# A one-core attention and gated-MLP layer: TensorE's branch turned over, a third gate bank, a new order before the first step, and matmuls that nobody reads

## The chip, the core and the metric

The kernel runs on one core of a Trainium2 chip. The time is the device time of one execution in microseconds; three runs of the kernel before are shown. TensorE (PE) multiplies, with its weight loads shown as PEld; VectorE (DVE), ScalarE (ACT) and GpSimd (POOL) work on tiles; SyncE (SP) issues the transfers.

## The reference, cut to what matters

One transformer layer on `x` of 8 batches x 1024 tokens x 128 channels:

```
latent = ln(x) @ W_basis.T                              # rank 64
scores = latent @ latent.T / 8, causal; att = softmax(scores)
x = x + ln((att @ (ln(x) @ W_v.T + b_v)) @ W_o.T + b_o)
h = silu(ln(x) @ w1.T * s1) * (ln(x) @ w2.T * s2)       # 512 wide, weights -1, 0, 1
h = gelu(h @ h1.T * s); h = gelu(h @ h2.T * s)
x = x + ln(h @ w3.T * s)
```

## The kernel before, in words

The program has two parts on every engine: attention, batch after batch (8 batches, written out), and the MLP in 16 steps of 512 tokens (steps 0 to 2 written out, steps 3 to 15 in a loop on TensorE). Engines are tied by semaphores only; the order on each engine is written by hand, so an instruction that waits holds all behind it on its engine.

**Attention.** Per batch: ACT normalises eight tiles of 128 tokens, TensorE turns them (`transpose_x`), `latents` multiplies by the basis, ACT rounds the latents to a high part (`round_lat`) and VectorE takes the rest (`lo_lat`). A first sweep of scores (`max_scores`, 12 chunks) only serves the rows' maxima: VectorE takes each chunk's maximum (`take_max`) and joins them (`join_max`), and `lay_max` (batches 0 and 7) or a transfer brings them into the operand. A second sweep (`scores`, 12 chunks of two passes) goes through ACT's exponential; POOL masks the diagonal chunks (`causal`); `attend` (plain f32, two passes) sums values; `project` applies the output weight. `step(b)` on TensorE (line 1276) mixes batch b's second sweep with batch b + 1's first one; `prep_step(b)` on VectorE (line 868) goes with it. Batch 0's first half stands ahead of the steps (lines 1336 to 1370).

`centre_output` on VectorE (line 794) makes the centred output weight that `project` needs. Layernorm 1 of batch b + 2 or b + 3 is made during step b: `ln1_stats` and `ln1_variance` on VectorE, a power on POOL (`rstd1`), the bias on VectorE (`ln1_scale`, line 774: `ln_bias` from `ln_mean` and `ln_rstd`), then ACT. In step 0 POOL's queue is: `rstd1(2)`, two copies of high latents (`copy_hm`), two chunks of low weights (`lo_weights`), four masks.

`keep_clock(n)` (line 1184) is n products of two 128x128 identities into a bank that nobody reads; seven stand at the start.

**MLP.** The weights -1, 0, 1 have no low part, but other weights could: the kernel takes the maximum of all low parts into a flag, TensorE loads it into a register (line 1414) and chooses between two complete versions of the MLP, `mlp(True)` with a third pass per product and `mlp(False)` without (line 1564). With these inputs the second runs. A step is: `up` for chunks 0 and 1 (gate and up products into `ps_g` and `ps_u`, two banks each, chunk c in bank c % 2), `down` of two steps before, `up` for chunks 2 and 3, then `hidden3` of the step before and `hidden2`, 64 passes. ACT's `silu` reads `ps_g`, VectorE's `gate_h1` reads `ps_u` and signals `gated`. `up` of chunk 2 or 3 waits for `gated` before it reuses the banks:

```
if c >= 2:
    pe.wait_ge(gated, KC * g + c - 1)
product(ps_g[:, c % 2, :], ...)
product(ps_u[:, c % 2, :], ...)
```

`ps_t` is a bank for transposed tiles; it is used in steps 0 and 1 and after the loop. `first` marks step 0, `second` step 1.

Of the kernel before, what the change touches and what calls it, by code (L numbers as in the profile page):

```python
# [8 lines left out]
I32 = mybir.dt.int32  # L9
# [11 lines left out]
def layer_kernel(nc, x, w_basis_dup_t, w_v, w_o_t, b_v, b_o, w_mlp_t, s_mlp, s_down, out):  # L21
# [45 lines left out]
    with ExitStack() as ctx:  # L67
# [18 lines left out]
        lo_flag = sb("lo_flag", [1, 1], I32)  # L86
# [73 lines left out]
        with ExitStack() as two:  # L160
            ps = lambda name, shape: two.enter_context(nc.psum_tensor(name, shape, F32))
            ps_t = ps("ps_t", [P, GT, P])
            ps_y = ps("ps_y", [P, GT, P])
            ps_g = ps("ps_g", [P, 2, BANK])
            ps_u = ps("ps_u", [P, 2, BANK])
            ps_h = ps("ps_h", [P, 2, BANK])

# [219 lines left out]
        def _(pool):  # L387
# [75 lines left out]
            for b in range(B):  # L463
# [44 lines left out]
        def _(act):  # L508
# [128 lines left out]
            def silu(g, c):  # L637
                act.wait_ge(g_done, KC * g + c + 1)
                act.activation(gate[:, c % 2, :], ps_g[:, c % 2, :], ACT.Silu,  # L639
                               scale=scales[:, 0, c:c + 1]).then_inc(gate_ready, 1)  # L640
# [34 lines left out]
            def mlp_step(g, has_t=True, has_3=True, has_y=True, first=False, second=False, first_y=False):  # L675


                silu(g, 0)
                silu(g, 1)
# [76 lines left out]
        def _(v):  # L756
# [113 lines left out]
            def prep_step(b):  # L870
# [7 lines left out]
                if b == 0:  # L878
                    ln1_variance(2, ln1_stats(2, 1))
                elif b + 2 < B:  # L880
                    ln1_scale(b + 2)
# [209 lines left out]
            take_max(0, 8, 9, 10, 11)  # L1091
            join_max(0)
            centre_output()
            ln1_stats(2, 0)
            for b in range(B - 1):
                prep_step(b)
# [8 lines left out]
            v.tensor_scalar(lo_flag[:], ps_prep[0:1, 1, 0:1], 0.0, None,  # L1105
                            ALU.is_gt).then_inc(flag_step, 1)
# [71 lines left out]
        def _(pe):  # L1178
# [5 lines left out]
            def keep_clock(n):  # L1184


                for _ in range(n):
                    pe.matmul(ps_s[:, 0, 0:P], ident[:], ident[:], start=True, stop=True)
# [87 lines left out]
            def step(b):  # L1276

                n = b + 1
                latents(n, 0)
                latents(n, 1)  # L1280
                if b > 0:
                    scores(b, 0)
# [16 lines left out]
                max_scores(n, 2)  # L1299
                attend(b, 4)  # L1300
                max_scores(n, 3)
                scores(b, 6)
# [33 lines left out]
            keep_clock(7)  # L1336
# [11 lines left out]
            pe.wait_ge(consts_ready, 1)  # L1348
            scores(0, 0)
# [64 lines left out]
            any_lo = pe.value_load(lo_flag[0:1, 0:1], min_val=0, max_val=1)  # L1414
# [98 lines left out]
            def mlp_step(g, general, has_3=True, has_y=True, first=False, second=False, first_y=False):  # L1513
# [5 lines left out]
                up(g, 0, general)  # L1519
                up(g, 1, general)  # L1520
# [12 lines left out]
                up(g, 2, general)  # L1533
                up(g, 3, general)
# [69 lines left out]
```

## Time and profile before

| | |
|---|---|
| runs, median (lowest, highest) | 514.84 us (514.52, 514.88) |
| profiled execution: its own time; its span | 517.11 us; 515.4 us |
| busy: PE, PEld | 494.7 us (96%), 382.0 us |
| busy: DVE, ACT, POOL | 424.1, 411.9, 142.9 us |
| mean granted clock of TensorE | 0.986 |

The span is the time from the first to the last instruction, the profiled execution's own time what the device took with what lies around it. A row of a group gives the line, engine, operation and tiles (out<-in). A matmul in f32 is two passes and shows as two instructions. "Idle before" is time in which the engine stood, with what ended it; "issue" means that no semaphore explains it. PEclk is TensorE's granted clock: 1.00 is 2.4 GHz, 0.50 is 1.2 GHz. The chain follows the end of the program back from releaser to releaser. Weight loads overlap with products, and starts of products can be some tenths of a microsecond ahead of their modelled work.

### The profile page before, as it was taken

To read this page: it belongs to the slowest core of one execution; us is meant where nothing else is said; L and a number is where in the kernel's file an instruction comes from. 1 tells how busy PE (TensorE), PEld (TensorE's weight loads), DVE (VectorE), ACT (ScalarE), POOL (GpSimd) and SP (SyncE) were. 2 spreads that over 40 slices of the span, in tenths; PEclk is the share of its full clock that TensorE was granted. 3 is DMA by queue.
4 is the path that set the end of the run, shared out by engine and by line. 5 is a ranking of instruction groups with operands and counts; after the bars stand their busy time and mean duration, and the time that the engine had idled before them with its cause. 6 is when DMAs were issued, how large, how long until landed. Compare 5 with 4: busy or idle time off the path is not lost.

```text
span 515.4 us, 7649 instructions
## 1 busy us (share of the span) xinstructions
PE 494.7 (96%) x2208; PEld 382.0 (74%) x2208; DVE 424.1 (82%) x1232; ACT 411.9 (80%) x725; POOL 142.9 (28%) x160
## 2 busy tenths in 40 slices
PE   5889999999999899999999999999999999999995
PEld 4646767676677477888888888888888888888884
DVE  5798899999986378887797797987977977977767
ACT  4657787787765489889899898898898998988973
POOL 5342554464463102001212312312222123122021
PEclk9889999999999899999999999999999999999998
DMA  6740000000000000111302302212123023021012
GB/s 171 272 124 1 2 0 2 1 2 0 1 2 1 3 1 2 41 56 33 97 20 81 102 20 81 77 46 81 46 65 93 20 81 102 20 81 62 20 43 61
DMA packets 37354, 25.95 MB, mean 50 GB/s; under 512 B 1825, under 2 KB 32466, under 8 KB 37330
## 3 DMA queue, kind: packets, MB, share of 16 engines
q1 hardware_dynamic: 37330, 25.66, 15.9%
q8 instruction: 11, 0.18, 0.2%
q14 instruction: 13, 0.11, 0.1%
HBM read 14.36 MB, written 11.27 MB: 50 GB/s over the span
## 4 chain that ended last, share of the span: by engine, by line
PE 88%; DVE 5%; ACT 3%; issue 2%; DMA 1%; POOL 1%; SPq 0%; POOLq 0%; DVEq 0%
PE ps_h L1425 43%; PE ps_yt L1259 11%; PE ps_g L1425 6%; PE ps_u L1425 6%; PE ps_y L1425 5%; PE ps_max L1216 3%; PE ps_s L1241 3%; PE ps_s L1243 3%; PE ps_prep L1199 3%; PE ps_prep L1272 2%; PE ps_prep L1194 1%; DVE lat_l L811 1%; PE ps_max L1272 1%; DVE lat_hl L808 1%; ACT xa L513 1%
## 5 line engine op out<-in xcount | busy, mean ns | idle before, releaser
L1425 PE MATMUL ps_h<-h_hi,w_hi 128*128 128x512 f32 (+1 forms) x520 | 198.3, 384 | 0.0
L1425 PE MATMUL ps_h<-h_lo,w_hi 128*128 128x512 f32 (+1 forms) x520 | 197.8, 383 | 0.0
L1425 PEld LDWEIGHTS ps_h<-h_hi,w_hi 128*128 128x128 f32 x520 | 97.7, 188 | 19.4 <-ACT h_full L650 0.2
L1425 PEld LDWEIGHTS ps_h<-h_lo,w_hi 128*128 128x128 f32 x520 | 97.7, 188 | 19.2
L446 POOL TENSOR_TENSOR ln_rstd<-ln_var,minus_half 128x8 f32<-128x8 f32 (+2 forms) x20 | 28.1, 1407 | 183.9 <-DVE ln_var L273 183.9
L973 DVE SCALAR_TENSOR_TENSOR h_full<-ps_u,scales,gate 128x512 f32<-128x512 f32 x64 | 46.4, 746 | 37.6 <-ACT gate L639 37.6
L1259 PE MATMUL ps_yt<-probs,xa 128*128 128x512 f32 (+1 forms) x192 | 76.3, 501 | 0.6 <-POOL probs L435 0.6
L532 ACT ACTIVATE probs<-ps_s 128x512 f32<-128x512 f32 (+1 forms) x96 | 45.4, 493 | 25.4 <-PE ps_s L1243 24.6
L650 ACT ACTIVATE h_full<-ps_h,scales 128x512 f32<-128x512 f32 x64 | 44.1, 690 | 22.3 <-PE ps_h L1425 11.0
L984 DVE TENSOR_TENSOR h_lo<-h_full,h_hi 128x512 fp32r<-128x512 f32 x64 | 46.0, 735 | 17.0 <-ACT h_hi L655 16.9
L490 POOL TENSOR_TENSOR x_sb<-x_sb,y_ln 128x512 f32 (+1 forms) x13 | 33.6, 2586 | 81.1 <-DVE y_ln L1003 81.1
L1216 PE MATMUL ps_max<-lat_hh 128*128 128x512 f32 (+2 forms) x96 | 46.7, 501 | 3.3 <-DVE row_max L819 2.6
L661 ACT ACTIVATE h_full<-ps_h,scales 128x512 f32<-128x512 f32 x60 | 41.4, 689 | 6.1 <-DVE h_lo L989 5.7
L989 DVE TENSOR_TENSOR h_lo<-h_full,h_hi 128x512 fp32r<-128x512 f32 x60 | 41.1, 686 | 4.4 <-ACT h_hi L666 3.5
L979 DVE TENSOR_TENSOR h_lo<-h_full,h_hi 128x512 fp32r<-128x512 f32 x64 | 42.5, 684 | 1.1 <-ACT h_hi L644 1.1
L1241 PE MATMUL ps_s<-lat_hl,lat_hh 128*128 128x512 f32 (+1 forms) x96 | 42.0, 440 | 1.4 <-DVE lat_l L811 0.9
L1259 PEld LDWEIGHTS ps_yt<-probs,xa 128*128 128x128 f32 x192 | 34.9, 195 | 10.8 <-issue 4.5
L639 ACT ACTIVATE gate<-ps_g,scales 128x512 f32<-128x512 f32 x64 | 42.4, 688 | 0.6 <-PE ps_g L1425 0.3
L655 ACT CAST h_hi<-h_full 128x512 fp32r<-128x512 f32 x64 | 39.7, 621 | 1.5
L435 POOL TENSOR_SCALAR_AFFINE_SELECT probs<-probs 128x128 f32<-128x128 f32 x64 | 20.2, 325 | 65.5 <-ACT probs L532 64.9
L644 ACT CAST h_hi<-h_full 128x512 fp32r<-128x512 f32 x64 | 38.0, 618 | 0.2 <-DVE h_full L973 0.2
L666 ACT CAST h_hi<-h_full 128x512 fp32r<-128x512 f32 x60 | 37.1, 620 | 1.0
(136 smaller groups left out, 928.3 us busy)
## 6 DMA issues: line engine op xcount, KB each, us to landing
out_dram<-x_sb SPq DMA_DIRECT2D x15, 256.0 KB, 2.3
x_sb<-x_dram SPq DMA_DIRECT2D x7, 512.0 KB, 3.8
y_rows<-y_blocks SPq DMA_DIRECT2D x14, 256.0 KB, 2.0
y_tok<-y_rows SPq DMA_DIRECT2D x14, 256.0 KB, 2.8
x_rows<-x_blocks SPq DMA_DIRECT2D x13, 256.0 KB, 2.0
xt_raw<-x_rows SPq DMA_DIRECT2D x13, 256.0 KB, 3.1
w_raw<-w_mlp_t_dram SPq DMA_DIRECT2D x1, 2816.0 KB, 12.2
x_sb<-x_dram SPq DMA_DIRECT2D x2, 256.0 KB, 3.2
```

The lines of the kernel that those rows point to most:

```text
L532: act.activation(probs[:, at:at + end - q], ps_s[:, n % 2, 0:end - q], ACT.Exp, scale=SCALE).then_inc(probs_ready, 1)
L639: act.activation(gate[:, c % 2, :], ps_g[:, c % 2, :], ACT.Silu, scale=scales[:, 0, c:c + 1]).then_inc(gate_ready, 1)
L650: act.activation(h2_full[:, c % 2, :], ps_h[:, c % 2, :], ACT.Gelu, scale=scales[:, 2, c:c + 1]).then_inc(h2_act, 1)
L661: act.activation(h3_full[:, c % 2, :], ps_h[:, c % 2, :], ACT.Gelu, scale=scales[:, 3, c:c + 1]).then_inc(h3_act, 1)
L973: v.scalar_tensor_tensor(out=h1_full[:, c, :], in0=ps_u[:, c % 2, :], scalar=scales[:, 1, c:c + 1], in1=gate[:, c % 2, :], op0=ALU.mult, o ...
L979: v.tensor_tensor(h1_lo[:, c, :], h1_full[:, c, :], h1_hi[:, c, :].bitcast(F32), ALU.subtract).then_inc(h1_ready, 1)
L984: v.tensor_tensor(h2_lo[:, c, :], h2_full[:, c % 2, :], h2_hi[:, c, :].bitcast(F32), ALU.subtract).then_inc(h2_ready, 1)
L989: v.tensor_tensor(h3_lo[:, c, :], h3_full[:, c % 2, :], h3_hi[:, c, :].bitcast(F32), ALU.subtract).then_inc(h3_ready, 1)
L1216: pe.matmul(ps_max[:, n % 2, 0:width], lat_hh[p][:, t * P:(t + 1) * P], lat_hh[p][:, k:k + width], start=True, stop=True).then_inc(max_sco ...
L1241: pe.matmul(ps_s[:, n % 2, 0:end - q], lat_hh[p][:, k], lat_hl[p][:, q:end], start=True, stop=False)
L1259: ins = pe.matmul(ps_yt[:, h, q - h * BANK:end - h * BANK], xn[b % 3][:, j, :], probs[:, at:at + end - q], start=(j == 0), stop=stop)
L1425: ins = pe.matmul(bank, w[:, chunk, cols], h[:, k, :], start=(k == 0 and n == 0), stop=(k == len(weights) - 1 and n == len(passes) - 1))
```

## The change

1. **Branch.** The flag is turned over (`no_lo`, 1 where the maximum is zero), and TensorE's `If` takes `mlp(False)`; `mlp(True)` stands under `Else`.
2. **Third gate bank.** From step 2 on, chunk 2's gate product goes to `ps_t` without a wait, and the wait for `gated` stands ahead of its up product. Chunk 3 uses bank 0 of `ps_g`.
3. **`down`** waits once for all four `h3_ready` instead of once per chunk.
4. **Order up to the first step.** On VectorE `centre_output` moves up between two maxima, and batch 2's statistics and variance stand ahead of step 0. On TensorE the latents of batch 1 stand ahead of step 0, around `lay_max`; in step 0 score 6 moves ahead of maxima 2 and 3. POOL waits for batch 2's bias (`ln1_ready`) behind `rstd1(2)`.
5. **Products that nobody reads.** 6 ahead of score 0, 8 ahead of maximum 11 of batch 0, 10 ahead of attend 4.

```
@@ POOL, step 0
                 else:
                     rstd1(2)
+                    pool.wait_ge(ln1_ready, ln1_nth(2))
...
                 if b + 1 < B:
                     copy_hm(b + 1, 0)
@@ ACT
+        G_BANKS = (ps_g[:, 0, :], ps_g[:, 1, :], ps_t[:].rearrange("p t c -> p (t c)"), ps_g[:, 0, :])
+        def g_bank(c, three):
+            return G_BANKS[c] if three else ps_g[:, c % 2, :]
...
-            def silu(g, c):
+            def silu(g, c, three):
                 act.wait_ge(g_done, KC * g + c + 1)
-                act.activation(gate[:, c % 2, :], ps_g[:, c % 2, :], ACT.Silu,
+                act.activation(gate[:, c % 2, :], g_bank(c, three), ACT.Silu,
@@ VectorE, prep_step, ahead of the steps, and the flag
-                if b == 0:
-                    ln1_variance(2, ln1_stats(2, 1))
-                elif b + 2 < B:
+                if 0 < b < B - 2:
                     ln1_scale(b + 2)
...
-            take_max(0, 8, 9, 10, 11)
+            take_max(0, 8)
+            centre_output()
+            take_max(0, 9, 10, 11)
             join_max(0)
-            centre_output()
             ln1_stats(2, 0)
+            ln1_variance(2, ln1_stats(2, 1))
...
-                            ALU.is_gt).then_inc(flag_step, 1)
+                            ALU.is_equal).then_inc(flag_step, 1)
@@ TensorE
-                latents(n, 0)
-                latents(n, 1)
                 if b > 0:
+                    latents(n, 0)
+                    latents(n, 1)
...
                 scores(b, 5)
-                max_scores(n, 2)
-                attend(b, 4)
-                max_scores(n, 3)
-                scores(b, 6)
+                if b == 0:
+                    keep_clock(10, ps_yt[:, 1, :])
+                    attend(b, 4)
+                    scores(b, 6)
+                    max_scores(n, 2, 3)
+                else:
+                    max_scores(n, 2)
+                    attend(b, 4)
+                    max_scores(n, 3)
+                    scores(b, 6)
...
             pe.wait_ge(consts_ready, 1)
+            keep_clock(6, ps_s[:, 0, :])
             scores(0, 0)
...
             attend(0, 3)
+            keep_clock(8, ps_s[:, 1, :])
             max_scores(0, 11)
             pe.wait_ge(lo_ready, 2)
             transpose_x(1, 1)
+            latents(1, 0)
             pe.wait_ge(max_joined, 1)
             lay_max(0, 1, ps_max)
+            latents(1, 1)
...
-            def up(g, c, general):
+            def up(g, c, general, three):
...
-                if c >= 2:
+                if c == 3 or c == 2 and not three:
                     pe.wait_ge(gated, KC * g + c - 1)
-                product(ps_g[:, c % 2, :], [(W1, columns(c))], xt_hi, xt_lo, general).then_inc(g_done, 1)
+                product(g_bank(c, three), [(W1, columns(c))], xt_hi, xt_lo, general).then_inc(g_done, 1)
+                if c == 2 and three:
+                    pe.wait_ge(gated, KC * g + 1)
                 product(ps_u[:, c % 2, :], [(W2, columns(c))], xt_hi, xt_lo, general).then_inc(u_done, 1)
...
+                pe.wait_ge(h3_ready, KC * (g + 1))
                 product(ps_y[:].rearrange("p t n -> p (t n)"), [(W3, columns(k)) for k in range(KC)],
-                        h3_hi, h3_lo, general, h3_ready, KC * g).then_inc(y_done, 1)
...
+                three = not (first or second)
...
-            with pe.If(any_lo):
+            with pe.If(none_lo):
+                mlp(False)
+            with pe.Else():
                 mlp(True)
-            with pe.Else():
-                mlp(False)
```

How the change moves instructions, at three places. First TensorE from batch 0's `lay_max` to score 6 of step 0; `ps_max` is the bank of the first sweep, `ps_s` of the second, `ps_yt` of the attends. Before:

```order
L1222 MATMUL ps_max<-ident,row_max 1x128 x4
L1199 MATMUL ps_prep<-xt,w_basis_x 128x512 x2
L1241 MATMUL ps_s<-lat_hl,lat_hh 128x512
L1243 MATMUL ps_s<-lat_hm,lat_l 128x512
L1216 MATMUL ps_max<-lat_hh 128x128
L1216 MATMUL ps_max<-lat_hh 128x256
L1241 MATMUL ps_s<-lat_hl,lat_hh 128x512
L1243 MATMUL ps_s<-lat_hm,lat_l 128x512
L1216 MATMUL ps_max<-lat_hh 128x384
L1259 MATMUL ps_yt<-probs,xa 128x512
L1216 MATMUL ps_max<-lat_hh 128x512
L1241 MATMUL ps_s<-lat_hl,lat_hh 128x512
```

And now:

```order
L1207 MATMUL ps_prep<-xt,w_basis_x 128x512
L1230 MATMUL ps_max<-ident,row_max 1x128 x4
L1207 MATMUL ps_prep<-xt,w_basis_x 128x512
L1249 MATMUL ps_s<-lat_hl,lat_hh 128x512
L1251 MATMUL ps_s<-lat_hm,lat_l 128x512
L1224 MATMUL ps_max<-lat_hh 128x128
L1224 MATMUL ps_max<-lat_hh 128x256
L1249 MATMUL ps_s<-lat_hl,lat_hh 128x512
L1251 MATMUL ps_s<-lat_hm,lat_l 128x512
L1196 MATMUL ps_yt<-ident 128x128 x10
L1267 MATMUL ps_yt<-probs,xa 128x512
L1249 MATMUL ps_s<-lat_hl,lat_hh 128x512
```

The two latents have left the step and stand around the four small transposes of `lay_max`, ten products of identities follow score 5, and score 6 comes right behind attend 4, ahead of the maxima that stood around it.

VectorE from batch 0's last maximum to batch 1's low latents, before:

```order
L819 ISA max_junk,row_max<-ps_max,mask_own 128x512
L819 ISA row_max 128x1
L829 TENSOR_TENSOR row_max<-row_max 128x4
L797 TENSOR_TENSOR w_x<-ps_yt,b_o_pad 128x128
L798 TENSOR_REDUCE w_mean<-w_x 128x1
L799 TENSOR_SCALAR w_mean<-w_mean 128x1
L800 COPY w_x<-ident 128x1
L801 TENSOR_SCALAR w_x<-w_x,w_mean 128x128
L765 BN_STATS bn<-x_sb 128x6 x4
L808 TENSOR_TENSOR lat_hl<-ps_prep,lat_hh 64x512
```

And now:

```order
L828 ISA max_junk,row_max<-ps_max,mask_own 128x512
L828 ISA row_max 128x1
L838 TENSOR_TENSOR row_max<-row_max 128x4
L774 BN_STATS bn<-x_sb 128x6 x8
L273 TENSOR_TENSOR ln_mean<-bn 128x8
L274 TENSOR_TENSOR ln_t<-bn 128x8
L275 TENSOR_SCALAR ln_mean<-ln_mean 128x8
L276 SCALAR_TENSOR_TENSOR ln_var<-bn 128x8
L278 SCALAR_TENSOR_TENSOR ln_t<-ln_t 128x8
L279 SCALAR_TENSOR_TENSOR ln_var<-ln_var,ln_t 128x8
L817 TENSOR_TENSOR lat_hl<-ps_prep,lat_hh 64x512
```

The five instructions of `centre_output` (`w_x`, `w_mean`) have left this place, three maxima up; the other half of batch 2's statistics has joined the first, and the variance (`ln_mean` to `ln_var`) follows at once.

TensorE at the branch, before:

```order
L1259 MATMUL ps_yt<-probs,xa 128x384
L1414 TENSOR_LOAD lo_flag
L1414 ISA x2
L1564 COMPARE_AND_BRANCH
L1425 MATMUL ps_g<-xt_hi,w_hi 128x512
L1425 MATMUL ps_g<-xt_lo,w_hi 128x512
L1425 MATMUL ps_g<-xt_hi,w_lo 128x512
```

And now:

```order
L1267 MATMUL ps_yt<-probs,xa 128x384
L1434 TENSOR_LOAD no_lo
L1434 ISA x2
L1589 COMPARE_AND_BRANCH
L1445 MATMUL ps_g<-xt_hi,w_hi 128x512
L1445 MATMUL ps_g<-xt_lo,w_hi 128x512
L1445 MATMUL ps_u<-xt_hi,w_hi 128x512
```

Behind the compare stood the version with `w_lo`, and the other one 618 rows further on (row 1053 of that list against row 435); now the version without it follows directly.

## Rows read from the trace of the kernel before

**Rows 1.** Windows: us; busy PE, PEld, DVE, ACT, POOL; PEclk, DMA share, GB/s.
```profile
17.00:18.00 1.00, 1.00 (x5) 1.00 (x4) 0.00 (x0) 0.96 (x3) 0.29 (x1) 0.50 1.05 393
...
31.00:32.00 1.00, 1.00 (x4) 0.67 (x2) 0.96 (x7) 0.00 (x0) 0.45 (x1) 0.50 0.99 300
...
178.00:179.00 1.00, 1.00 (x4) 0.81 (x3) 0.00 (x0) 0.99 (x2) 0.00 (x0) 0.50 0.00 0
46.00:174.00 128.00, 127.29 (x585) 87.22 (x584) 110.71 (x413) 90.77 (x209) 62.02 (x90) 1.00 0.01 1
```

**Rows 2.** Timeline of PE, 5 to 46 us: start, us, operation, [idle before <-releaser].
```profile
5.54 3.19 PE L1188 MATMUL ps_s<-ident 128*128 128x128 f32 x14
...
16.07 0.47 PE L1241 MATMUL ps_s<-lat_hl,lat_hh 128*128 128x512 f32 x1 [0.85 <-DVE lat_l L811]
...
24.80 1.88 PE L1199 MATMUL ps_prep<-xt,w_basis_x 128*128 128x512 f32 x4
...
29.55 0.44 PE L1216 MATMUL ps_max<-lat_hh 128*128 128x384 f32 x1 [1.70 <-DVE row_max L819]
...
41.30 1.12 PE L1259 MATMUL ps_yt<-probs,xa 128*128 128x512 f32 x2 [0.64 <-POOL probs L435]
...
45.13 2.02 PE L1199 MATMUL ps_prep<-xt,w_basis_x 128*128 128x512 f32 x4
```

**Rows 3.** The chain that ended last: start us, us, what (xcount merged).
```profile
33.73 2.72 DVE ln_bias L778
...
47.96 0.89 PE ps_max L1272 x8
...
54.63 0.86 PE ps_yt L1259 x2
...
198.28 14.53 PE ps_h L1425 x64
```

**Rows 4.** Timeline of DVE and of POOL, 31 to 38 us.
```profile
31.86 0.69 DVE L819 CUSTOM_DVE_ANT_0 max_junk<-ps_max,mask_own 128x512 bf16<-128x512 f32 x1
...
33.16 2.03 POOL L426 TENSOR_TENSOR lat_hm<-lat_hh,ones 64x512 fp32r<-64x512 f32 x2
...
33.64 2.79 DVE L778 SCALAR_TENSOR_TENSOR ln_bias<-ln_mean,ln_rstd 128x8 f32<-128x8 f32 x1
...
35.15 2.49 POOL L452 TENSOR_TENSOR w_lo<-w_raw,w_hi 128x512 fp32r<-128x512 f32 x2
```

**Rows 5.** All bias instructions by their line: ns min/median/max, first and last start us.
```profile
L778 DVE SCALAR_TENSOR_TENSOR ln_bias<-ln_mean,ln_rstd x9: 148/165/2795, 7.0 to 129.1; 128x8 f32<-128x8 f32 x7, 128x4 f32<-128x4 f32 x2
```

**Rows 6.** TensorE's own sequencer (PEldq) by line: flag, jump, the loop's jump, last drain.
```profile
L1414 PEldq SEQ_ASSERT  x1: 32/32/32, 172.4 to 172.4; - x1
...
L1564 PEldq COMPARE_BRANCH  x1: 3881/3881/3881, 172.5 to 172.5; - x1
...
L1547 PEldq COMPARE_BRANCH  x13: 76/208/235, 250.5 to 493.2; - x13
...
L67 PEldq DRAIN  x1: 487/487/487, 509.9 to 509.9; - x1
```

**Rows 7.** Timeline of PE and DVE behind the branch.
```profile
176.56 0.47 PE L1425 MATMUL ps_g<-xt_hi,w_hi 128*128 128x512 f32 x1 [2.18 <-issue]
...
179.59 1.41 DVE L973 SCALAR_TENSOR_TENSOR h_full<-ps_u,scales,gate 128x512 f32<-128x512 f32 x2 [8.41 <-ACT gate L639]
...
181.53 0.48 PE L1425 MATMUL ps_g<-xt_hi,w_hi 128*128 128x512 f32 x1
```

**Rows 8.** Timeline of PE and PEld in MLP steps 2 and 4.
```profile
216.13 0.39 PE L1425 MATMUL ps_y<-h_lo,w_hi 128*128 128x512 f32 x1
...
216.38 0.19 PEld L1425 LDWEIGHTS ps_g<-xt_hi,w_hi 128*128 128x128 f32 x1 [0.28 <-DVE h_full L973]
...
216.72 0.40 PE L1425 MATMUL ps_g<-xt_lo,w_hi 128*128 128x512 f32 x1
...
253.12 0.40 PE L1425 MATMUL ps_g<-xt_hi,w_hi 128*128 128x512 f32 x1
```

More of the change, by code:

```diff
@@ L85, in layer_kernel @@
         lo_parts = sb("lo_parts", [P, B - 1])
-        lo_flag = sb("lo_flag", [1, 1], I32)
+        no_lo = sb("no_lo", [1, 1], I32)
         bn = sb("bn", [P, NT, 6])
@@ L675, in mlp_step @@
             def mlp_step(g, has_t=True, has_3=True, has_y=True, first=False, second=False, first_y=False):
-                silu(g, 0)
-                silu(g, 1)
+                three = not (first or second)
+                silu(g, 0, three)
+                silu(g, 1, three)
                 if first:
@@ L686, in mlp_step @@
                 hi_h1(g, 0)
-                silu(g, 2)
+                silu(g, 2, three)
                 hi_h1(g, 1)
-                silu(g, 3)
+                silu(g, 3, three)
                 if first:
@@ L1104, in _ @@
             v.wait_ge(flag_step, 2)
-            v.tensor_scalar(lo_flag[:], ps_prep[0:1, 1, 0:1], 0.0, None,
-                            ALU.is_gt).then_inc(flag_step, 1)
+            v.tensor_scalar(no_lo[:], ps_prep[0:1, 1, 0:1], 0.0, None,
+                            ALU.is_equal).then_inc(flag_step, 1)
             add_x1(B - 2)
@@ L1182, in _, with keep_clock @@
             pe.matmul(ps_yt[:, 0, 0:P], fold[:], w_basis[:], start=True, stop=True).then_inc(basis_done, 1)
-            def keep_clock(n):
+            def keep_clock(n, bank):
                 for _ in range(n):
-                    pe.matmul(ps_s[:, 0, 0:P], ident[:], ident[:], start=True, stop=True)
+                    pe.matmul(bank[:, 0:P], ident[:], ident[:], start=True, stop=True)
             def transpose_x(b, h):
@@ L1334, in step @@
                     lay_max(n, 1, ps_max)
-            keep_clock(7)
+            keep_clock(7, ps_s[:, 0, :])
             pe.wait_ge(xn_dve_ready, 1)
@@ L1413, in _ @@
             pe.wait_ge(flag_step, 3)
-            any_lo = pe.value_load(lo_flag[0:1, 0:1], min_val=0, max_val=1)
+            none_lo = pe.value_load(no_lo[0:1, 0:1], min_val=0, max_val=1)
             def product(bank, weights, hi, lo, general, ready=None, before=0):
@@ L1481, in down @@
                     pe.wait_ge(o_ready, NG * B)
+                pe.wait_ge(h3_ready, KC * (g + 1))
                 product(ps_y[:].rearrange("p t n -> p (t n)"), [(W3, columns(k)) for k in range(KC)],
-                        h3_hi, h3_lo, general, h3_ready, KC * g).then_inc(y_done, 1)
+                        h3_hi, h3_lo, general).then_inc(y_done, 1)
             def last_h3(h, c, general):
@@ L1518, in mlp_step @@
                     pe.wait_ge(probs_ready, NCH * B)
-                up(g, 0, general)
-                up(g, 1, general)
+                three = not (first or second)
+                up(g, 0, general, three)
+                up(g, 1, general, three)
                 if first:
@@ L1532, in mlp_step @@
                     down(g - 2, general, first_y)
-                up(g, 2, general)
-                up(g, 3, general)
+                up(g, 2, general, three)
+                up(g, 3, general, three)
                 if second:
```

## The prediction

> **What bounds the kernel now.** I read the mean busy time of a long stretch first, then TensorE's granted clock by the microsecond, then TensorE's timeline where either is low, and last the chain of waits there. From 46 to 174 us TensorE is busy 127.29 of 128 us at clock 1.00 [rows 1]: in that stretch nothing but less TensorE work would help, and whatever reaches it earlier ends earlier by as much. The MLP steps are dense too: 64 passes follow one another in 14.53 us, 0.227 each [rows 3]. What can be gained lies in three places: the start up to 45 us, the hole at 174 us, and one small stall in each MLP step.
>
> In the start TensorE's rows show an idle of 0.85 us at 16 us and one of 1.70 us at 29.5 us [rows 2], and the clock reads 0.50 shortly behind each [rows 1]: 1.2 instead of 2.4 GHz. In the second such stretch VectorE, too, loses time: the 128x8 bias instruction of batch 2, whose shortest takes 148 ns, takes 2795 ns [rows 5]. It runs while POOL makes copies and low weights [rows 4], and the chain goes through it [rows 3]. At 174 us the conditional jump of TensorE takes 3881 ns [rows 6]; 2.18 us pass after the last product in the queue [rows 7], and behind the hole the clock is 0.50 again [rows 1].
>
> The sum is made against the profiled execution (517.11 us, span 515.4); the median of the runs is 514.84, 2.3 us lower. The same saving is taken off both.
>
> **First term, the start.** At the full level a pass over 512 columns takes 0.23 us (so a score of two passes 0.46, and fewer columns in proportion), an attend of 512 columns in plain f32 0.86, and eight 129-wide passes 0.89 [rows 3]. A product that nobody reads is two passes over 128 columns, so about 2 x 0.111 = 0.22 us; 24 of them are 5.3 us of added TensorE work. At the low level the price doubles: the 14 passes at 5.54 us took 3.19 us, 0.228 each [rows 2].
>
> *Up to step 0's first score.* After the maximum at 14.95 us TensorE now does: 14 idle products 3.1, scores 0 to 3 1.2, the weight product 0.2, maxima 1.3, attends 2.2, eight transposes 0.9, two latents 1.9 (1.88 in [rows 2]), four small transposes 0.4: 11.1 us. I add 0.45 us of waits (ACT's normalised tiles at 20.3 us, and maxima that wait for VectorE, which now centres the output between them, 1.1 us that it did later before). That gives 26.5 us. Before, the latents that opened step 0 ended at 24.80 + 1.88 = 26.7 us [rows 2]. So the full clock pays for the added products, and no more. VectorE now makes batch 2's variance before the step (1.7 us more there), and comes to the second half of the low latents at 30.0 instead of 29.2 us; ten idle products cover that.
>
> *Step 0.* Score 4, two maxima, score 5 (1.1 us), ten idle products (2.2), attend 4 (0.86) and score 6 (0.46) put the third maximum at 31.1 us; before it stood at 29.55 [rows 2]. VectorE then takes three maxima of up to 0.69 us each [rows 4], and the bias instruction ends at about 33.6 us. Before it ended at 33.64 + 2.79 = 36.43 [rows 4]. The new wait holds POOL's copies and low weights (2.03 + 2.49 us [rows 4]) until then, so nothing of POOL runs beside it. Queued behind that wait are also the four masks of step 0's second half: POOL is free at 38.1 us, and the first mask is wanted at 38.7. That cover is thin, 0.6 us; each 0.1 us beyond it is paid. Who else waits (the scores of step 1, the reduction of low weights) comes later than 40 us.
>
> From the bias on, ACT's chain (copy, normalisations, exponentials) and POOL's mask lead to attend 8. It took 41.30 - 36.43 = 4.87 us before [rows 2, 4]. Now it starts when the first projection has been copied, at 34.2 us (attend 5 ends at 33.2, the projection at 33.8). Attend 8 comes at 39.1 us instead of 41.30: **2.2 us earlier**. TensorE's own work would be there at 38.2. Everything from attend 8 to step 1 (45.13, [rows 2]) is the same order as before, and the dense stretch carries the 2.2 us on.
>
> Bounds: with no wait of TensorE at all, 11.1 + 14.9 us of products from 14.95 us end at 41.0 instead of 45.13: a gain of 4.2. If the clock falls twice as before, about 1.7 us each time (the stretch from 30.3 to 33.7 us ran at half the pace [rows 1]), the term is 2.2 - 3.4 = -1.2. I take 2.2, as it is built from rows at the full level.
>
> What VectorE's bias instruction would cost without the new wait is where row and rule differ. The row shows 2.79 us: it stood through the end of both POOL copies (35.2 us) and began only when the first low-weight instruction ended, near 36.4 [rows 4]. The Trainium skill ("SBUF — State Buffer", Who interferes with whom) says that a VectorE instruction with two SBUF inputs blocks until the GpSimd instruction that reads SBUF has finished. By that the instruction would have been through after the first copy, near 34.2 us, and the term would be near nothing instead of 2.2. No sum here uses that; the row's 36.43 stands.
>
> **Second term, the branch.** The path that runs now follows the compare directly, and the general one lies behind it. The first MLP product then follows the last attend at 174.4 us instead of 176.56 [rows 7]: 2.16 us. Behind it, TensorE needed 4.97 us at the low level from the first product to gate chunk 2 (176.56 to 181.53 [rows 7]). At the full level its work there is 8 x 0.233 + 0.65 + 0.44 + 0.45 = 3.4 us, but it must wait for VectorE's first gate product, which began 3.03 us after the first product [rows 7] (ACT's table load and Silu lie in between) and takes 0.7: 3.8 us. So 4.97 - 3.80 = 1.17 us more. **Sum 3.3 us.** The waits that come up in step 0 of the MLP (about 0.25 to 0.35 us each, four of them) are ACT's and VectorE's pace, the same as before. Bounds: 2.16 if the low level comes anyway, 3.73 if TensorE's work decides.
>
> At the end of the program TensorE has to jump over the general path. Its last drain begins at 509.9 us and takes 0.49 [rows 6], and the span ends at 515.4; 3.9 us fit, so I cost it at nothing. What hides it is VectorE's last layernorm and the last store.
>
> **Third term, the third gate bank.** In steps 2 to 15 (14 steps) the gate product of chunk 2 no longer waits for VectorE's first gate product. Its weight load waited 0.28 us for that; on TensorE the loss is the spacing: 216.13 to 216.72 is 0.59 us for two passes [rows 8] that take 0.233 each elsewhere in that part, so 0.12 us a step. 14 x 0.12 = **1.65 us**. The wait now stands one product later, 0.47 us, when the gate product is done. Bounds 0 to 1.7.
>
> **The rest at nothing.** The w3 product waits once for four semaphores instead of one by one: the passes of the third hidden layer it needs were done a step before. The flag's other comparison is the same instruction. The centring that moves up is the same five instructions.
>
> Sum: 2.2 + 3.3 + 1.65 = 7.15 us: 517.11 becomes 509.96 in a profiled execution, and 514.84 becomes **507.7 us**.
>
> **The rivals.**
> *A: the idle products don't hold the clock, or a new hole opens where ACT or VectorE is late.* For: 24 products are a lot of work in front of waits of 0.85 and 1.70 us [rows 2] and a third between them. Against: the passes at 5.54 us stand before a stretch at the full level. One to two falls cost 1.7 to 3.4 us: 509.4 to 511.1.
> *B: the hole at 174 us stays, as the jump isn't what takes the time.* For: the wait and the load of the flag stand before it too. Against: their last row stands at 172.4 us, the jump at 172.5, and the jump alone is 3881 ns [rows 6]. Price 3.3: 511.0.
> *C: the wait for the gate only moves on.* Price 1.65: 509.3.
> *D, slower: the MLP loop's jump back becomes as dear as this one.* The whole path moves to another place in the program. Now the loop's 13 jumps take 76 to 235 ns and come 2.6 us ahead of the next step's first product (250.5 against 253.12 [rows 6, 8]). At 3.88 us each they would show by 3.88 - 0.2 - 2.6 = 1.1 us, 12 times: 13 us, 520.6 us. It decides from 2.8 us a jump. Against: the loop is as long as before, but for three register instructions, and it ran from one place 13 times. The Trainium skill ("Runtime: NRT & Kernel Launch", Instruction fetch mechanics) says that a taken branch whose target is outside a window of two pages has to fetch it; by that the loop is safe only where its start and end share that window, which no row shows for the new place.
>
> **How the numbers follow.** The forecast's chance is 0.62, A 0.15, C 0.10, B 0.08, D 0.05. All but D are faster by more than 0.2% (1.0 us, about what a measurement can tell here). I keep 0.02 for no change and give 0.93 to faster. The best bounds give 4.2 + 3.7 + 1.7 = 9.6, hence 505.2; A and B at full price reach 511.1. The range 505.0 to 511.0 leaves out D and the joint cases.
>
> **What the profile would show.** Right: no clock below 1.00 before the last stretch; the bias instruction at 0.15 us near 33.6; attend 8 of batch 0 near 39 us; no hole before the first MLP product; the weight load of chunk 2 without a wait. Wrong: a clock of 0.50 between 16 and 45 us, a long jump in front of the MLP or in its loop, or POOL's masks holding attend 8.

## The result, and the profile after

The kernel after takes **510.5 us** (median of 5, 509.6 to 511.8) against 514.84 before (median of 5 beside it): a ratio of 0.9925, with a 95% interval of 0.9903 to 0.9947. That is 4.3 us faster, inside the range of 505.0 to 511.0; the forecast was 507.7 us, or 7.15 us less. Its profiled execution took 510.5 us, span 508.8, so it stands at the median, while the one of before stood 2.3 us above its own. Profile against profile the gain is 515.4 - 508.8 = 6.6 us.

Windows of after, columns as in [rows 1], the same stretches:

```profile
17.00:18.00 1.00, 1.00 (x7) 0.88 (x6) 0.20 (x2) 0.49 (x1) 0.00 (x0) 1.00 1.05 385
31.00:32.00 1.00, 1.00 (x6) 0.68 (x4) 0.01 (x2) 0.16 (x1) 0.00 (x0) 1.00 0.63 190
46.00:174.00 128.00, 127.28 (x587) 87.65 (x586) 109.39 (x412) 90.12 (x208) 61.99 (x90) 1.00 0.01 1
178.00:179.00 1.00, 1.00 (x6) 0.79 (x5) 0.93 (x2) 1.00 (x3) 0.00 (x0) 1.00 0.00 0
```

The clock is 1.00 in the three places where [rows 1] show 0.50, and stays there until the last stretch (from 504 us). TensorE's timeline in the start (L1196 are the idle products, two passes each):

```profile
14.43 0.47 PE L1224 MATMUL ps_max<-lat_hh 128*128 128x512 f32 x1 [0.35 <-DVE row_max L828]
...
15.45 1.55 PE L1196 MATMUL ps_s<-ident 128*128 128x128 f32 x12
16.75 0.48 PE L1249 MATMUL ps_s<-lat_hl,lat_hh 128*128 128x512 f32 x1
...
22.10 1.95 PE L1196 MATMUL ps_s<-ident 128*128 128x128 f32 x16
23.81 0.48 PE L1224 MATMUL ps_max<-lat_hh 128*128 128x512 f32 x1
...
28.26 2.40 PE L1196 MATMUL ps_yt<-ident 128*128 128x128 f32 x20
...
32.91 0.47 PE L1224 MATMUL ps_max<-lat_hh 128*128 128x512 f32 x1 [0.51 <-DVE row_max L828]
...
39.92 1.13 PE L1267 MATMUL ps_yt<-probs,xa 128*128 128x512 f32 x2 [0.69 <-POOL probs L441]
...
43.76 2.02 PE L1207 MATMUL ps_prep<-xt,w_basis_x 128*128 128x512 f32 x4
```

The waits of 0.85 and 1.70 us [rows 2] are gone, and products stand in their place. Attend 8 comes at 39.92 us instead of 41.30 and step 1 at 43.76 instead of 45.13. VectorE and POOL, timeline:

```profile
34.02 0.16 DVE L787 SCALAR_TENSOR_TENSOR ln_bias<-ln_mean,ln_rstd 128x8 f32<-128x8 f32 x1
...
34.26 2.03 POOL L432 TENSOR_TENSOR lat_hm<-lat_hh,ones 64x512 fp32r<-64x512 f32 x2 [4.92 <-DVE ln_bias L787]
36.25 2.51 POOL L458 TENSOR_TENSOR w_lo<-w_raw,w_hi 128x512 fp32r<-128x512 f32 x2
```

The bias instruction takes 0.16 us instead of 2.79 [rows 4]; POOL waited 4.92 us for it. TensorE's sequencer, by line:

```profile
L1589 PEldq COMPARE_BRANCH  x2: 89/2020/3951, 171.2 to 503.3; - x2
...
L1571 PEldq COMPARE_BRANCH  x13: 76/208/245, 245.3 to 486.6; - x13
```

The compare falls through in 89 ns; the long jump (3951 ns) now stands at the end, from 503.3 to 507.2, within the span of 508.8 us. The loop's jump costs what it did [rows 6]. TensorE behind the branch, and (the last four rows) at gate chunk 2 of an MLP step:

```profile
172.58 0.69 PE L1445 MATMUL ps_g<-xt_hi,w_hi 128*128 128x512 f32 x1
...
176.57 0.50 PE L1445 MATMUL ps_g<-xt_hi,w_hi 128*128 128x512 f32 x1
...
211.18 0.39 PE L1445 MATMUL ps_y<-h_lo,w_hi 128*128 128x512 f32 x1
211.19 0.19 PEld L1445 LDWEIGHTS ps_t<-xt_hi,w_hi 128*128 128x128 f32 x1
211.41 0.40 PE L1445 MATMUL ps_t<-xt_hi,w_hi 128*128 128x512 f32 x1
211.64 0.40 PE L1445 MATMUL ps_t<-xt_lo,w_hi 128*128 128x512 f32 x1
```

The MLP's first product follows the attends without a hole [rows 7], and the weight load of chunk 2 waits for nothing: two passes take 0.46 us (211.18 to 211.64) instead of 0.59 [rows 8].

So nearly everything is there as forecast (attend 8 was forecast near 39 us), and the medians still differ by 2.8 us less than forecast. The experiments look for these 2.8 us.

### The profile page after: what moved, and what is told of

It is laid out like the page before. It is cut to its first block, busy times and chain, and to the rows that moved or that the text cites. A ratio compares the mean times of both kernels' runs of the same rounds, so it can differ in the third digit from the quotient of the medians.

```text
span 508.8 us, 7708 instructions
## 1 busy us (share of the span) xinstructions
PE 493.1 (97%) x2256; PEld 385.5 (76%) x2256; DVE 421.5 (83%) x1232; ACT 409.7 (81%) x725; POOL 142.9 (28%) x160
## 4 chain that ended last, share of the span: by engine, by line
PE 90%; DVE 4%; ACT 3%; issue 1%; DMA 1%; POOL 1%; SPq 0%; POOLq 0%; DVEq 0%; ACTq 0%
PE ps_h L1445 44%; PE ps_yt L1267 11%; PE ps_y L1445 5%; PE ps_u L1445 5%; PE ps_g L1445 4%; PE ps_max L1224 3%; PE ps_s L1249 3%; PE ps_s L1251 3%; PE ps_prep L1207 3%; PE ps_prep L1280 2%; PE ps_prep L1202 1%; PE ps_t L1445 1%; PE ps_s L1196 1%; PE ps_max L1280 1%; DMA w_basis<-w_basis_dup_t_dram 1%
## 5 line engine op out<-in xcount | busy, mean ns | idle before, releaser
L1267 PE MATMUL ps_yt<-probs,xa 128*128 128x512 f32 (+1 forms) x192 | 74.5, 491 | 0.7 <-POOL probs L441 0.7
L658 ACT ACTIVATE h_full<-ps_h,scales 128x512 f32<-128x512 f32 x64 | 44.1, 689 | 22.1 <-PE ps_h L1445 11.1
L1224 PE MATMUL ps_max<-lat_hh 128*128 128x512 f32 (+2 forms) x96 | 45.1, 486 | 1.3 <-DVE row_max L828 1.1
L828 DVE CUSTOM_DVE_ANT_0 max_junk<-ps_max,mask_own 128x128 bf16<-128x128 f32 (+1 forms) x64 | 30.4, 488 | 10.4 <-PE ps_max L1224 9.7
```

Source lines behind the costliest of these rows:

```text
L658: act.activation(h2_full[:, c % 2, :], ps_h[:, c % 2, :], ACT.Gelu, scale=scales[:, 2, c:c + 1]).then_inc(h2_act, 1)
L1224: pe.matmul(ps_max[:, n % 2, 0:width], lat_hh[p][:, t * P:(t + 1) * P], lat_hh[p][:, k:k + width], start=True, stop=True).then_inc(max_sco ...
L1267: ins = pe.matmul(ps_yt[:, h, q - h * BANK:end - h * BANK], xn[b % 3][:, j, :], probs[:, at:at + end - q], start=(j == 0), stop=stop)
```

## The experiments

Each kernel is compared with runs of before on the same chip. Before's own median differs by up to 0.8 us between the chips, and medians scatter by about 1 us, so the profiles are compared too, by one measure that leaves out when the first data arrive: **T**, the time on TensorE from the maximum that waits 0.35 us for VectorE (14.43 us above) to the first latent of step 1 (43.76): 29.33 us for after, 45.13 [rows 2] - 14.04 = 31.09 for before. Where before's T starts:

```profile
14.04 0.47 PE L1216 MATMUL ps_max<-lat_hh 128*128 128x512 f32 x1 [0.35 <-DVE row_max L819]
```

| kernel | median us (runs) | before beside it | ratio to before, 95% | T us | clock falls in T |
| --- | --- | --- | --- | --- | --- |
| before | 515.15 (56, all chips) |  | 1 | 31.09 | 16 to 20, 30 to 34 us |
| branch alone | 513.67 (12) | 514.92 | 0.9973 (0.9950 to 0.9996) | 29.66 | none |
| bank alone | 513.74 (12) | 514.92 | 0.9974 (0.9951 to 0.9997) | 31.07 | 16 to 20, 29 to 34 |
| branch and bank | 512.11 (11) | 514.92 | 0.9929 (0.9906 to 0.9952) | 33.31 | 15 to 23, 39 to 43 |
| POOL's wait alone | 514.15 (12) | 515.63 | 0.9960 (0.9940 to 0.9980) | 30.44 | 15 to 23 |
| after | 510.50 (5) | 514.84 | 0.9925 (0.9903 to 0.9947) | 29.33 | none |
| after, no products | 508.78 (6) | 514.92 | 0.9864 (0.9833 to 0.9895) | 28.47 | 16 to 20 |
| after, no products, no POOL wait | 509.92 (6) | 515.63 | 0.9886 (0.9852 to 0.9920) | 28.42 | 16 to 20 |
| after, products 6, 0, 0 | 509.24 (6) | 515.63 | 0.9863 (0.9833 to 0.9894) | 27.53 | none |
| after, products 3, 2, 3 | 508.06 (6) | 515.63 | 0.9853 (0.9820 to 0.9886) | 27.26 | none |
| 3, 8, 3 | 509.27 (4) | 514.85 | 0.9893 (0.9868 to 0.9918) | 28.04 | none |
| 3, 2, 10 | 508.80 (5) | 514.85 | 0.9885 (0.9861 to 0.9909) | 28.22 | none |
| 3, 2, 3, no POOL wait | 507.96 (4) | 514.85 | 0.9869 (0.9844 to 0.9894) | 27.23 | none |
| 3, 2, 3, old branch | 509.76 (6) | 514.85 | 0.9905 (0.9883 to 0.9927) | 27.23 | none |

T and the falls are those of the one profile that each kernel has. A row "3, 8, 3" gives the numbers of products at the three places.

**Branch alone.** In before:

```
-                            ALU.is_gt).then_inc(flag_step, 1)
+                            ALU.is_equal).then_inc(flag_step, 1)
...
             with pe.If(any_lo):
+                mlp(False)
+            with pe.Else():
                 mlp(True)
-            with pe.Else():
-                mlp(False)
```

> The kernel before with only the branch turned over. The whole change gave 4.3 us in the medians; its three terms were forecast as 2.2 (start), 3.3 (branch) and 1.65 (third bank), 7.15 in all, so one of them is worth about 2.8 less in usual executions. Theory 1 (the start is the term that falls short, since usual executions of the kernel before lose less of the clock there than the one profiled): 3.3 us below the kernel before, 511.5. Theory 2 (the start gives its 2.2, and the branch falls short, since usual executions already have the clock back soon behind the hole): 0.5 us below, 514.3. Both expect that the profile shows the MLP's first product right behind the last attend, without the jump of 3.88 us between them.

Measured: 1.25 us below before, between the two theories. As both expected, the MLP's first product follows without a hole (at 172.70 us, where the last attends began at 169.72). The profiled execution showed why the sum of the forecast has no firm base. Windows and timeline of this kernel:

```profile
17.00:18.00 1.00, 1.00 (x8) 0.81 (x6) 0.22 (x1) 1.00 (x3) 0.29 (x1) 1.00 1.05 393
31.00:32.00 1.00, 1.00 (x4) 0.48 (x4) 0.96 (x4) 0.00 (x0) 1.00 (x2) 1.00 0.75 228
```

```profile
14.20 0.47 PE L1216 MATMUL ps_max<-lat_hh 128*128 128x512 f32 x1 [0.35 <-DVE row_max L819]
...
16.24 0.47 PE L1241 MATMUL ps_s<-lat_hl,lat_hh 128*128 128x512 f32 x1 [0.85 <-DVE lat_l L811]
...
28.29 0.44 PE L1216 MATMUL ps_max<-lat_hh 128*128 128x384 f32 x1 [1.72 <-DVE row_max L819]
...
40.04 1.13 PE L1259 MATMUL ps_yt<-probs,xa 128*128 128x512 f32 x2 [0.65 <-POOL probs L435]
...
43.86 2.02 PE L1199 MATMUL ps_prep<-xt,w_basis_x 128*128 128x512 f32 x4
```

Its start is that of before, with the same waits of 0.85 and 1.7 us, and the clock stays at 1.00: T is 29.66, 1.43 us less than in the profile of before, and only 0.33 more than after's. Its last store was late as well: SyncE waited for it 3.2 us. That wait, and TensorE's sequencer at the branch:

```profile
SPq L67 <- DMA out_dram<-x_sb: 3.2, 1, 3.2
```

```profile
L1564 PEldq COMPARE_BRANCH  x2: 89/1906/3724, 171.3 to 505.0; - x2
```

Before and after wait 1.4 us for it. The wait is 1.4 or 1.5 us in ten of the fourteen profiles and 2.6 to 3.2 in four, and all four are among the ten with the branch turned over, whose long jump stands at the end. There the jump and the wait go together: with a jump of 3.34 to 3.72 us (3.72 here) the store is late, with one of 3.83 to 4.20 (3.95 in after) it isn't. So the branch may well have a part in these 1.2 to 1.8 us; how the two hang together is not shown. The two runs of this kernel with a mean clock of 0.995 or more have a median of 512.43 us, the 13 such runs of before 514.46: 2.0 less.

**Bank alone**: in before, `silu` and `up` take gate chunk 2 from the third bank in steps 2 to 15, as the diff of the change has it.

> The kernel before with only the third gate bank. By the forecast's term 14 x 0.12 = 1.65 us below the kernel before, 513.2; so by theory 1. By theory 2 with the bank as the term that falls short: no difference, 514.8.

Measured: 1.2 us below, near the 1.65. The profile gives it without the start: from gate chunk 0 of step 1 to the end of VectorE's last instruction, 319.50 us (190.29 to 509.79) against 321.17 before (191.97 to 513.14), so **1.67 us**. Both ends, here and then in before (timelines of TensorE and VectorE):

```profile
190.29 0.40 PE L1431 MATMUL ps_g<-xt_hi,w_hi 128*128 128x512 f32 x1
...
509.18 0.61 DVE L1155 SCALAR_TENSOR_TENSOR x_sb<-y_tok,ln_rstd,x_sb 128x128 f32<-128x128 f32 x2 [0.37 <-POOL ln_rstd L451]
```

```profile
191.97 0.40 PE L1425 MATMUL ps_g<-xt_hi,w_hi 128*128 128x512 f32 x1
...
512.53 0.61 DVE L1149 SCALAR_TENSOR_TENSOR x_sb<-y_tok,ln_rstd,x_sb 128x128 f32<-128x128 f32 x2 [0.37 <-POOL ln_rstd L446]
```

This execution has the old branch, and shows it with the clock held (window, then timeline):

```profile
178.00:179.00 1.00, 1.00 (x9) 0.95 (x8) 0.00 (x0) 0.99 (x3) 0.00 (x0) 1.00 0.00 0
```

```profile
176.05 0.47 PE L1431 MATMUL ps_g<-xt_hi,w_hi 128*128 128x512 f32 x1 [1.78 <-issue]
...
179.82 0.50 PE L1431 MATMUL ps_g<-xt_hi,w_hi 128*128 128x512 f32 x1
```

From the first product to chunk 2 it takes 3.77 us, not the 4.97 of [rows 7]: behind the same kind of hole the clock did not fall.

**Branch and bank**, both of the above.

> The kernel before with the branch turned over and the third gate bank; so the kernel after without anything of the new start, and without the single wait of the w3 product. Theory 1: 4.95 us below the kernel before, 509.9, so no worse than the whole change (510.5). Theory 2: about 2.1 us below, 512.7, so 2.2 above the whole change.

Measured: 2.8 us below, nearer to theory 2. In the profile the clock fell twice (T 33.31) and the last store was late (2.6 us), so a median of this kernel holds losses that neither of the two terms counts. Theory 1 in its first form, that the branch is worth 3.3 us in any execution, does not fit: its five runs with a mean clock of 0.995 or more have a median of 511.77, 2.7 below those of before, where 4.95 were expected.

**After without the 24 products**: the three calls `keep_clock(6, ...)`, `keep_clock(8, ...)` and `keep_clock(10, ...)` taken out.

> The kernel after without the 24 idle products in front of the three waits; all else of the new start stays. Theory 1 (the clock mostly holds in usual executions anyway): within 1 us of the kernel after, 509.5 to 511.5; if the products only fill time in which TensorE waits, no difference at all. Theory 2 (the products hold the clock): it falls once or twice, 1.7 to 3.4 us above the kernel after, 512.2 to 513.9, and the profile shows a clock of 0.50 between 15 and 45 us.

Measured: 1.7 us *below* after in the medians, 0.9 in T (28.47 against 29.33); neither theory allowed that. And it is faster although the clock fell once (window, then timeline):

```profile
17.00:18.00 1.00, 1.00 (x5) 0.90 (x5) 0.00 (x0) 0.62 (x2) 0.00 (x0) 0.50 1.06 395
```

```profile
16.11 0.77 PE L1249 MATMUL ps_s<-lat_hl,lat_hh 128*128 128x512 f32 x1 [0.85 <-DVE lat_l L820]
...
42.54 2.02 PE L1207 MATMUL ps_prep<-xt,w_basis_x 128*128 128x512 f32 x4
```

The new theory: the order gives what was forecast, and the products take it back, as most of them stand beyond the waits. The next runs test that.

**The same without POOL's wait** (`pool.wait_ge(ln1_ready, ln1_nth(2))` taken out).

> The kernel after without the 24 idle products and without POOL's wait for batch 2's scale; the new order stays. Without the products alone it took 508.78. Theory 1 (the start's gain comes from POOL's wait, which frees VectorE's bias instruction): the instruction stalls again behind POOL's copy and low weights, by up to 2.6 us, and attend 8 is later by 1 to 2.4 us: 509.8 to 511.2, so the gain over the two other edits together (512.11) is mostly gone. Theory 2 (the gain comes from the order, and the wait only moves POOL's work): within 0.5 us of 508.8.

Its six runs scatter by 3.3 us and its interval overlaps the other's, so the median (1.1 us above; 0.4 with each set against before on its own chip) decides nothing; T says 28.42 against 28.47, no difference. The pair with few products, further down, settles it.

**POOL's wait alone**: in before,

```
                     rstd1(2)
+                    pool.wait_ge(ln1_ready, ln1_nth(2))
```

> The kernel before with only POOL's wait for batch 2's scale. Theory 1 (the wait by itself gives the start's gain): the bias instruction takes 0.15 us instead of 2.79, and the kernel is 1 to 2 us below the one before, 512.9 to 513.9. Theory 2 (the gain needs the new order): within 0.5 us of it, 514.4 to 515.4, as POOL's masks are then late in place of the bias.

Measured: 1.5 us below, theory 1. Timeline of TensorE and the bias instructions' line:

```profile
30.50 0.44 PE L1217 MATMUL ps_max<-lat_hh 128*128 128x384 f32 x1 [1.70 <-DVE row_max L820]
...
40.07 1.12 PE L1260 MATMUL ps_yt<-probs,xa 128*128 128x512 f32 x2 [0.68 <-POOL probs L435]
```

```profile
L779 DVE SCALAR_TENSOR_TENSOR ln_bias<-ln_mean,ln_rstd x9: 148/164/168, 6.8 to 127.8; 128x8 f32<-128x8 f32 x7, 128x4 f32<-128x4 f32 x2
```

From the third maximum to attend 8 it takes 9.57 us against 11.75 [rows 2]: the stall was worth **2.2 us**, the size of the forecast's first term. The clock is no rival for it: in branch alone, at a full clock, the same stretch takes 11.75 us too (28.29 to 40.04), so the second fall of before, which lies in it, cost nothing there. This kernel's two runs with a mean clock of 0.995 or more have a median of 512.17, 2.3 below those of before.

**Products 3, 2 and 3** in place of 6, 8 and 10:

```
-                    keep_clock(10, ps_yt[:, 1, :])
+                    keep_clock(3, ps_yt[:, 1, :])
...
-            keep_clock(6, ps_s[:, 0, :])
+            keep_clock(3, ps_s[:, 0, :])
...
-            keep_clock(8, ps_s[:, 1, :])
+            keep_clock(2, ps_s[:, 1, :])
```

> The kernel after with 3, 2 and 3 idle products instead of 6, 8 and 10: 0.65, 0.43 and 0.65 us, which fit into the waits of 0.85, 0.54 and 0.80 us that the kernel without products has there. Theory 1 (products cost only what stands beyond the wait, and those within it hold the clock): no clock below 1.00 up to 45 us, and 0.3 to 1.2 below the kernel without products: 507.6 to 508.5. Theory 2 (so few do nothing for the clock, or it seldom falls there): the same as without products, 508.8. Theory 3 (each product costs its time, also inside a wait): 1.7 us above, 510.5.

Measured: 508.06, theory 1; T is 27.26, the clock 1.00 all the way (window at 17 us; where T starts, the first group of three, step 1, and gate chunk 2 of the MLP's first step):

```profile
17.00:18.00 1.00, 1.00 (x8) 0.82 (x7) 0.37 (x1) 1.00 (x3) 0.44 (x2) 1.00 1.05 393
```

```profile
14.03 0.47 PE L1224 MATMUL ps_max<-lat_hh 128*128 128x512 f32 x1 [0.35 <-DVE row_max L828]
...
15.05 0.88 PE L1196 MATMUL ps_s<-ident 128*128 128x128 f32 x6
...
41.29 2.02 PE L1207 MATMUL ps_prep<-xt,w_basis_x 128*128 128x512 f32 x4
...
174.10 0.50 PE L1445 MATMUL ps_g<-xt_hi,w_hi 128*128 128x512 f32 x1
```

Sixteen products fewer bring step 1 forward by 29.33 - 27.26 = **2.07 us**. The median lies 2.4 us below after's, not taken beside it, and its ratio to before is 0.9853 against 0.9925. Against the kernel without products the medians decide nothing (0.7 us, overlapping intervals).

**Only the six in front of score 0.**

> The kernel after with the six idle products in front of score 0, without the eight and the ten behind. The six take 1.3 us where the wait without them is 0.85, so they cost 0.45 us by themselves and the others the rest of the 1.7 us. Theory 1 (the products' time beyond the waits is the whole price): 509.2, less 0.3 to 0.9 where the six hold the clock at 16 us; that is 508.3 to 509.2. Theory 2 (the six carry the price, since all behind them is late): 510.0 to 510.5.

Measured: 509.24, at the upper edge of theory 1, with a last store that was late in the profile (2.8 us); T is 27.53, 0.27 above the kernel with 3, 2 and 3. The three more in front of score 0 thus cost little.

**The price of the eight and of the ten**, each put back alone.

> The kernel with 3, 2 and 3 idle products (508.06), with eight again in place of the two in front of maximum 11. Theory 1 (a product beyond the wait is paid in full, since TensorE is what the order waits for there): six more of 0.22 us are 1.3 us, 509.4, and step 1 begins 1.3 us later in the profile, at 42.6. Theory 2 (these eight are covered by work of ACT or VectorE that is late anyway): the same as with two, 508.1, and step 1 at 41.3.

> The kernel with 3, 2 and 3 idle products (508.06), with ten again in place of the three in front of attend 4. Theory 1 (paid in full beyond the wait): seven more are 1.5 us less the 0.3 us that TensorE waits at the next maximum, 1.2 us; 509.3, and step 1 at 42.5. Theory 2 (covered, as the prediction had it): 508.1, and step 1 at 41.3.

Measured: T is 28.04 and 28.22, so six more products in front of maximum 11 cost 0.78 us of their 1.3, and seven more in front of attend 4 cost 0.96 of their 1.5. Most is paid and part is covered, between the theories. Together they are 1.74 of the 2.07 us; the other 0.33 would lie with the first group, near the 0.27 of the six alone. The medians (1.2 and 0.7 above 508.06; 1.3 and 0.8 above the 507.96 of the next kernel, which ran on their chip) point the same way.

**Products 3, 2 and 3 without POOL's wait.**

> The kernel with 3, 2 and 3 idle products without POOL's wait for batch 2's scale. Theory 1 (the wait is needed): the bias instruction stalls by 0.8 us or more and attend 8 comes later than at 37.47 us, 0.5 to 1.5 us above the kernel with the wait: 508.6 to 509.6. Theory 2 (the new order already brings the bias instruction clear of most of POOL's work): within 0.4 us of 508.06, attend 8 at 37.5.

Measured: 507.96, T 27.23, theory 2. Timeline of POOL and VectorE:

```profile
27.82 2.03 POOL L432 TENSOR_TENSOR lat_hm<-lat_hh,ones 64x512 fp32r<-64x512 f32 x2
29.81 2.49 POOL L458 TENSOR_TENSOR w_lo<-w_raw,w_hi 128x512 fp32r<-128x512 f32 x2
```

```profile
31.54 0.79 DVE L786 SCALAR_TENSOR_TENSOR ln_bias<-ln_mean,ln_rstd 128x8 f32<-128x8 f32 x1
```

As VectorE makes batch 2's variance before step 0 now, POOL's copies start at 27.82 us instead of 33.16 [rows 4], and its low weights are done at 32.30. The bias instruction still stalls until then (0.79 us), and T is no longer for it. Order and wait are two cures of one stall; either is enough.

**Products 3, 2 and 3 with the old branch.**

> The kernel with 3, 2 and 3 idle products and the branch as it was before. Theory 1 (the clock seldom falls behind the hole, so that only the hole and the first steps of the pipe are paid): 2.0 us above 508.06, 510.0 to 510.2, with the clock at 1.00 from 172 to 180 us. Theory 2 (the forecast's term holds, as the clock falls there): 3.3 us above, 511.4, with 0.50 somewhere from 172 to 180 us.

Measured: 509.76, 1.7 above 508.06 and 1.8 above the 507.96 of its own chip, theory 1; the clock is 1.00 from 168 to 184 us. Timeline:

```profile
171.63 0.47 PE L1445 MATMUL ps_g<-xt_hi,w_hi 128*128 128x512 f32 x1 [1.67 <-issue]
...
175.41 0.50 PE L1445 MATMUL ps_g<-xt_hi,w_hi 128*128 128x512 f32 x1
```

From step 1's first latent (40.82) to chunk 2 it takes 134.59 us, against 174.10 - 41.29 = 132.81 with the branch turned over: **1.8 us**. In the profile of before it was 136.40 [rows 2, 7], another 1.8 more: 1.2 from the first product to chunk 2 (4.97 against 3.78), where the clock fell, and 0.5 in the hole (2.18 against 1.67).

## Why the forecast held, and where it was too large

The median lies inside the range partly by luck: it is 0.5 us from the upper end, and one of the three terms is nearly absent from it.

**The base.** The step that failed is "The same saving is taken off both". The clock falls of [rows 1] belong to the execution that was profiled, not to every execution of the kernel. The mean granted clock of the 56 runs of before sorts them: 13 runs at 0.995 or more have a median of 514.46 us, 31 between 0.989 and 0.993 one of 515.19, and 12 below 0.989 one of 517.32. The profiled one (517.11, clock 0.986) is of the last kind. Its falls cost 1.43 us in the start (T against branch alone) and 1.2 behind the hole, and the hole was 0.4 to 0.5 us longer than in the two profiles with the old branch and a full clock there (the jump took 3.88 us, against 3.32 and 3.40). All this was in the sum, and a run at a full clock has none of the falls to give back. What the 31 in the middle lost, a fall or a late last store, no profile shows.

Against the profiled execution itself the sum came out: T is 1.76 us shorter (forecast 2.2), from step 1's first latent to gate chunk 0 of the MLP's step 1 it takes 143.27 us instead of 146.84, 3.57 less (forecast 3.3), and from there to VectorE's end 319.50 instead of 321.17, 1.67 less (forecast 1.65). T began 0.39 us later, which leaves the 6.6 us. The two ends in after:

```profile
187.03 0.40 PE L1445 MATMUL ps_g<-xt_hi,w_hi 128*128 128x512 f32 x1
...
505.92 0.61 DVE L1158 SCALAR_TENSOR_TENSOR x_sb<-y_tok,ln_rstd,x_sb 128x128 f32<-128x128 f32 x2 [0.37 <-POOL ln_rstd L452]
```

**The start: forecast 2.2, at a full clock about 0.3 (T of branch alone, 29.66, against 29.33).** The cause was read rightly: VectorE's stall is worth 2.2 us (POOL's wait alone), and with the few products the new order makes T 29.66 - 27.26 = 2.4 us shorter at equal clock. What failed is "the full clock pays for the added products, and no more". That holds where the clock fell twice before (1.43 us; the bound of 3.4 for two falls was too large, as the second cost nothing); an execution of before that keeps the full clock has nothing to pay them with, and the 16 products too many cost 2.07 us. "Ten idle products cover that" was wrong too: 0.96 us of them show. (The rounded terms up to step 0's first score add up to 11.2, not 11.1 us; nothing hangs on it.) The thin cover of POOL's masks held: POOL was done at 36.25 + 2.51 = 38.76 us, and its mask then waited for ScalarE. As for the rule weighed there, the few products without POOL's wait show the simple case: one POOL instruction was left, and VectorE's instruction was through, at 32.33 us, as that one ended at 32.30. The Trainium skill ("SBUF — State Buffer", Who interferes with whom) has it so: a VectorE instruction with two SBUF inputs contends with a GpSimd instruction that reads SBUF, and the lock is exclusive; the 2.79 us across several POOL instructions [rows 4] are not that case, and the row stood.

**The branch: forecast 3.3, at a full clock 1.8 to 2.0.** The hole goes, as forecast. The 1.17 us for a clock that falls behind it was mis-sized: with the old branch the clock stayed up there in two of the four profiles (3.77 and 3.78 us to chunk 2, where the new path takes 3.99), so this part is -0.2. The hole itself is 1.67, 1.78, 1.87 and 2.18 us in the four, behind jumps of 3.32, 3.40, 3.58 and 3.88. At the end of the program "I cost it at nothing" holds in after's profile, where the jump ends 1.6 us ahead of the span, but not safely: the last store was late by 1.2 to 1.8 us in four of the ten profiles with the new branch and in none of the four with the old one. If that is the jump's doing, it takes some 0.6 us off a mean (an estimate: 4 of 10 times 1.5), and branch alone's 1.25 us in the medians would be no surprise.

**The bank: forecast 1.65, measured 1.67.** The 0.12 us a step were read from spacing, and no clock is in them. The single wait of the w3 product, put at nothing, showed nothing: the stretch of 319.50 us is the same in after, which has it, and in bank alone and branch and bank, which do not.

Together 0.3 + 1.9 + 1.67 = 3.9 us at a full clock. Before's median beside after (514.84) lies 0.4 us above its runs at the highest clock (514.46), and after has less of that to lose; that gives the 4.3 us measured, nearer than medians with this scatter can show.

**The rivals.** A came true in its price, though not in its way: no clock fell in the profile of after ahead of its end, but the products cost what the order gave. B, C and D are excluded by the rows of after. What two of after's five runs (511.4 and 511.84, mean clock 0.994) lost was not seen, as no profile of them exists: a late last store or a fall of the clock would both do.

**Do the products hold the clock?** Probably, and a few are enough. Of the runs of all kernels with products in front of score 0, 32 of 36 have a mean clock of 0.995 or more; of those without, 30 of 115. Most of these have the old order or the old branch too; with the new order and branch and no products it is 5 of 12. It's a rough count, since the mean takes in the low clock at the end: the profiled run of branch alone, with no fall before its last microseconds and a late last store, reads 0.993. What the hold is worth is below what the medians tell apart: 508.06 with eight products, 508.78 without any; in the profiles, T is 27.26 against 28.47 with one fall.

## What to carry to other kernels

Before a saving is summed from one profile, compare that execution's mean granted clock and time with those of the other runs: a term that only repairs a clock fall is worth its price times the share of runs in which it falls. Work that only fills a wait has to be sized to that wait; here 8 products in place of 24 kept the clock and saved 2.1 us of T. Put the path that runs right behind the compare, and look at what the jump meets where it then stands; when two edits cure one stall, try each alone.

## What the runs showed of the hardware

The same wait ends differently from one execution to the next: 0.85 us in front of score 0 is followed by a clock of 0.50 in before (16.07 us [rows 1, 2]) and of 1.00 in branch alone (16.24 us), which has the same instructions up to there. The Trainium skill ("TensorE: Matmul & The Clock Gate", Part 1: the HAM clock gate) says that the activity window runs freely and isn't reset when a kernel starts; the traces agree so far as the first fall begins 1.8 to 2.6 us behind the maximum where T starts, in four profiles with the same TensorE work up to there (before, bank alone, branch and bank, POOL's wait alone), and not at all in the fifth (branch alone). TensorE's jump over a whole version of the MLP takes 3.3 to 4.2 us in the fourteen profiles (3881 ns in before, 3951 in after), the compare that falls through 89 to 93 ns. And SyncE's wait for the last store is 1.4 or 1.5 us in ten profiles and 2.6 to 3.2 in four, all four with a jump of under 3.8 us at the end; that alone scatters the times by up to 1.8 us.
